# Shared MLP of the first half in blocks of 512 moving tokens, and own buffers for the last output tiles

## The edit

Of the shared MLP's first half, one unit is now a block of 4 tiles (512 tokens) by 128 hidden columns, 16 units in all. Weights are stationary and 512 tokens of `x_T` move, so that the hidden values come out transposed. The transposed x of all 16 tiles is kept from scoring. Gate/up of unit u is followed by the down products of unit u-1, which add up in four PSUM banks. The splits of the experts' gate and up weights go in the order 0, 7, 1, 2, 4, 3, 5, 6, all on ScalarE and VectorE, each expert from a raw buffer of its own; expert e's products wait for e + 3 splits. The 8 chunks of the routing's one-hot products run in units 5 to 8, all added up in PSUM. At the end, the last 16 output tiles have a buffer each (`last_z`), the gathers take their rows from `pos` directly, and the result is written over `last_x`.

```diff
-    R_CHUNKS = (2, 1, 1)
+    R_CHUNKS = (8, 1, 1)
-    KEPT = 2 * XB
+    KEPT = HALF
+    SPLIT_ORDER = (0, 7, 1, 2, 4, 3, 5, 6)
+    GU_AHEAD = 3
+    UNITS = KEPT // XB * KC
+    ROUTE_STEPS = {1: 0, 2: 1, 3: 2, 4: 3, 10: 5}
+    HOT_FROM, HOTS = 5, TOP * NT // CHUNK // 2
+    HI_STEPS = {6: 0, 7: 7, 10: 1, 13: 2}
+    LO_STEPS = {9: 0, 10: 7, 11: 1, 14: 2}
...
+            def b_gate_up(u, n):
+                if n == 0 and u:
+                    pe.wait_ge(s_max_done, u)
+                if n == 1 and u:
+                    pe.wait_ge(s_hid_done, u)
+                block, m = u // KC, u % KC
+                product(ps_gu[n], lambda l, c: sh_w[:, n, l, c, m * P:(m + 1) * P],
+                        lambda r, c: x_T[:, block, r, c, :], KC).then_inc(s_gu_done, 1)
...
+            def b_down(u):
+                block, m = u // KC, u % KC
+                pe.wait_ge(s_hT_hi, u + 1)
+                pe.wait_ge(s_hT_lo, u + 1)
+                for t in range(XB):
+                    if m == 0 and block:
+                        pe.wait_ge(s_p_copied, (block - 1) * XB + t + 1)
+                    for n, (l, r) in enumerate(PASSES):
+                        ins = pe.matmul(ps_p[t], rows_T[:, u % 2, l, t, :], sh_w[:, 2, r, m, :],
+                                        start=m + n == 0, stop=m == KC - 1 and n == len(PASSES) - 1)
...
-                pe.wait_ge(gu_lo, e + 1)
+                pe.wait_ge(gu_lo, e + GU_AHEAD)
...
+            for u in range(UNITS):                       # VectorE
+                dve.wait_ge(s_leak_done, u + 1)
+                tt(b_leak[:, :], b_leak[:, :], ps_gu[0], ALU.max).then_inc(s_max_done, 1)
+                if u == 0:
+                    split_shared(0, [2])
+                if HOT_FROM <= u < HOT_FROM + HOTS:
+                    hots(0, 2 * (u - HOT_FROM))
+                dve.wait_ge(s_max_done, u + 1)
+                dve.wait_ge(s_gu_done, 2 * u + 2)
+                tt(b_hid[:, :], b_leak[:, :], ps_gu[1], ALU.mult).then_inc(s_hid_done, 1)
+                dve.wait_ge(s_hT_hi, u + 1)
+                tt(rows_T[:, u % 2, 1, :, :].rearrange("p c n -> p (c n)"), b_hid[:, :],
+                   rows_T[:, u % 2, 0, :, :].rearrange("p c n -> p (c n)").bitcast(F32),
+                   ALU.subtract).then_inc(s_hT_lo, 1)
+                if u in ROUTE_STEPS:
+                    route(0, ROUTE_STEPS[u])
+                if HOT_FROM <= u < HOT_FROM + HOTS:
+                    hots(0, 2 * (u - HOT_FROM) + 1)
+                if u in LO_STEPS:
+                    gu_low(LO_STEPS[u])
...
+            gu_low(4)
             rows_lo(0, 0, 0)
...
+            gu_low(3)
+            rows_lo(0, 1, 1)
+            gu_low(5)
+            gu_low(6, counts=GU_AHEAD)
...
-            run(pool, lambda f, b: gather_z(2, f, b), HALF, NT - FD, FD)
-            for f in range(NT - FD, NT):
-                gather_z(2, f, f % FD, last=f == NT - 1)
+            for j in range(HALF):
+                for k in range(TOP):
+                    gather_by(pos[2][:, k, j:j + 1], last_z[:, j, k, :], ffn_out[1], last_gathered[j])
...
+                stt(out=last_z[:, j, 0, :], in0=last_z[:, j, 0, :], scalar=share[2][:, 0, j:j + 1],
+                    in1=last_x[:, j, :], op0=ALU.mult, op1=ALU.add).then_inc(f_half, 1)
+                dve.wait_ge(f_half, HALF + j + 1)
+                stt(out=last_x[:, j, :], in0=last_z[:, j, 1, :], scalar=share[2][:, 1, j:j + 1],
+                    in1=last_z[:, j, 0, :], op0=ALU.mult, op1=ALU.add).then_inc(f_done, 1)
```

More of the change, by code:

```diff
@@ L68, in moe_kernel @@
     XBUF = 4
-    KEPT = 2 * XB
-    X_ORDER = tuple(range(2, XBLOCKS)) + (0, 1)
+    KEPT = HALF
+    X_ORDER = tuple(range(KEPT // XB, XBLOCKS)) + tuple(range(KEPT // XB))
+    XKEEP = KEPT // XB
     FD = 4
@@ L74, in moe_kernel @@
     EARLY = 4
+    SPLIT_ORDER = (0, 7, 1, 2, 4, 3, 5, 6)
+    GU_AHEAD = 3
+    GU_ALL = E - 1 + GU_AHEAD
     LAST_DEAD = 2
@@ L166, in moe_kernel @@
         hid = sb("hid", [P, M], F32)
+        hid_T_at = cursor[0]
         hid_T = sb("hid_T", [P, 2, MC, P], F32R)
+        until(nc.sbuf_usable_end)
+        at(leak_at)
+        b_leak = sb("b_leak", [P, XB * P], F32)
+        until(hid_T_at)
+        at(hid_T_at)
+        b_hid = sb("b_hid", [P, XB * P], F32)
         until(nc.sbuf_usable_end)
@@ L234, in moe_kernel, with raw_at @@
         until(work_at)
-        at(shared_at)
-        late_raw = [sb(f"late_raw{e}", [P, KC, 2 * M], F32) for e in range(EARLY, E - 1)]
+        gu_raw = {}
+        def raw_at(e, offset):
+            at(offset)
+            gu_raw[e] = sb(f"gu_raw{e}", [P, KC, 2 * M], F32)
+        for e in (0, 1, 2, 7):
+            raw_at(e, big_at + e * W_EXPERT + W_EXPERT // 2)
+        raw_at(3, down_at + 3 * W_EXPERT // 2)
+        until(shared_at)
+        for e in (4, 5, 6):
+            raw_at(e, shared_at + (e - EARLY) * W_EXPERT // 2)
         until(work_at)
-        at(spare_at + W_EXPERT // 2)
-        late_raw.append(sb("late_raw_own", [P, KC, 2 * M], F32))
-        until(down_at)
         at(shared_at)
@@ L367, in moe_kernel @@
         gu_loaded = sems("gu_loaded", 2)
-        late_loaded = x_loaded[:E - EARLY]
+        raw_loaded = {e: (x_loaded[e % 4], 16 * (XBLOCKS // XBUF) + 32 * (1 + e // 4)) for e in (0, 1, 2, 4, 5, 6)}
+        raw_loaded[3] = gu_loaded[0], 32
+        raw_loaded[7] = gu_loaded[1], 32
         gu_hi = sem("gu_hi")
@@ L446, in all_turns @@
             return 16 * ((count + depth - 1 - buf) // depth)
+        last_gathered = gathered[0] + gathered[1] + gathered[2] + c_gathered + f_gathered
+        last_before = ([all_turns(R_SLOTS[0], b) for b in range(2)]
+                       + [all_turns(R_SLOTS[n], b, ROWS_RING) for n in (1, 2) for b in range(ROWS_RING)]
+                       + [TOP * all_turns(HALF, b) for b in range(2)]
+                       + [TOP * all_turns(HALF, b, FD) for b in range(FD)])
         def run(eng, step, first, last, by):
@@ L457, in moe_kernel, with splits_before @@
         NS = R_SLOTS[0]
[L460 to L463, removed]
+        UNITS = KEPT // XB * KC
[3 more added lines that the diff above has]
+        LO_STEPS = {9: 0, 10: 7, 11: 1, 14: 2}
+        def splits_before(e):
+            return SPLIT_ORDER.index(e)
         Y_STEPS = HALF // 2
@@ L548, in store_p, with load_raw @@
                 sp.dma_start(p_rows[bass.ds(j * P, P), :], res[:, b, :]).then_inc(p_stored[b], 16)
[L551 to L558, removed]
+            def load_raw(e):
                 for n, w in enumerate((w_gate, w_up)):
-                    sp.dma_start(late_raw[e - EARLY][:, :, n * M:(n + 1) * M],
-                                 w[e].rearrange("(k p) m -> p k m", p=P)).then_inc(late_loaded[e - EARLY], 16)
-            run(sp, lambda j, b: store_p(j - 4, b), 4, EARLY_LOOP, 2)
+                    sp.dma_start(gu_raw[e][:, :, n * M:(n + 1) * M],
+                                 w[e].rearrange("(k p) m -> p k m", p=P)).then_inc(raw_loaded[e][0], 16)
+            sp.wait_ge(x_turned, NT)
+            load_raw(3)
             sp.wait_ge(x_scored, XBLOCKS)
[L565 to L569, removed]
-                    sp.wait_ge(routed[0], 1)
[L571 to L574, removed]
+            load_raw(7)
+            for b in range(KEPT // XB):
+                if b < 3:
+                    sp.wait_ge(s_gu_done, 2 * KC * (b + 1))
+                    load_raw(b)
+                for t in range(XB):
+                    store_p(b * XB + t, t % 2)
+                if b == 1:
+                    sp.wait_ge(routed[0], 1)
+                    for e in (4, 5):
+                        sp.wait_ge(gu_hi, splits_before(e - 4) + 1)
+                        load_raw(e)
+                if b == 2:
+                    sp.wait_ge(gu_hi, splits_before(2) + 1)
+                    load_raw(6)
             def store_slots(n, dram, s, b):
@@ L736, in _, with load_down @@
                                channel_multiplier=lanes).then_inc(iota_ready, 1)
[L739 to L755, removed]
+            def load_down(n):
                 part = slice(n * E // DOWN_LOADS, (n + 1) * E // DOWN_LOADS)
-                pool.wait_ge(s_turned, HALF - KEPT - 2 * (DOWN_LOADS - 1 - n))
                 pool.dma_start(down_w[:, part, :, :].rearrange("p e k h -> p (e k) h"),
                                w_down[part].rearrange("e (k p) h -> p (e k) h", p=P)).then_inc(down_loaded, 16)
+            pool.wait_ge(x_turned, NT)
+            for n in range(DOWN_LOADS - 1):
+                load_down(n)
             def gather_by(column, dst, src, done):
@@ L903, in _ @@
                 gather_ffn(2, s, s % ROWS_RING, last=s == NF - 1)
-            pool.wait_ge(f_done, HALF - FD + 1)
-            copy_token_cols(2, 0, HALF % 4, f_col_copied)
             for b in range(2):
                 pool.wait_ge(res_stored[2][b], all_turns(NF, b))
-            run(pool, lambda f, b: gather_z(2, f, b), HALF, NT - FD, FD)
-            for f in range(NT - FD, NT):
```

(188 more changed lines are left out.)

119 lines of the change are left out of this document (36 added, 83 removed).

## The computation

```python
logits = (x @ wt.T + repeat(g @ wg.T)) / 2
topk_w, topk_idx = top_k(softmax(logits), 2)         # weights normalised
y_all = (leaky(x @ w_gate[e]) * (x @ w_up[e])) @ w_down[e]      # 512 -> 256 -> 512
p = leaky(x @ sw_gate) * (x @ sw_up) @ sw_down       # shared MLP, 512 -> 512 -> 512
y = sum_k(topk_w[k] * y_all[topk_idx[k]]) + p
topw, sel = top_k(y @ Wg.T, 2); topw = softmax(topw)
out = x + sum_k(topw[k] * (y @ We[sel[k]].T + be[sel[k]]))
```

## Where the time went without the edit

| what | value |
|---|---|
| median of three runs | 1138.05 us (1129.35 to 1139.12) |
| the profiled execution: its own time, its span | 1136.27 us, 1134.5 us |
| TensorE matmul busy | 1030.5 us (91%) |
| VectorE busy | 669.9 us (59%) |
| ScalarE busy | 394.3 us (35%) |
| GpSimd busy | 352.5 us (31%) |
| share of the chain that ended last | TensorE 82%, VectorE 7%, DMA 4%, issue 3% |
| stretch 48 to 236 us | TensorE 169.75 us busy, VectorE 104.81, ScalarE 48.28, mean granted clock 0.93 |
| stretch 1085 to 1134.5 us | TensorE 0 us busy, VectorE 23.16, GpSimd 31.14, DMA share 0.76 |

### One profiled run, no edit

The page is one execution under the profiler, slowest core; times in us unless marked ns, Lnnn a source line. Parts: engine busy times, 40 slices in busy tenths (PEclk is TensorE's granted clock), DMA queues, the critical chain, the costliest instruction groups (busy, mean ns, idle before and its releaser), DMA issues.

```text
span 1134.5 us, 20343 instructions
## 1 busy us (share of the span) xinstructions
PE 1030.5 (91%) x5242; PEld 837.3 (74%) x5243; DVE 669.9 (59%) x1150; ACT 394.3 (35%) x739; POOL 352.5 (31%) x523
## 2 busy tenths in 40 slices
PE   7999979989999999999989999999799999999800
PEld 5677858767877887787858888888687887888600
DVE  5669633366666666666666554676556544666434
ACT  4412312355555555555563222332311111111100
POOL 0104120132222222222206541212333335777175
PEclk9998989989999999999999999999999999999955
DMA  8502253325334334334428884543754457999787
GB/s 316 186 19 93 75 176 130 111 66 182 98 108 111 98 105 111 98 105 111 110 89 282 302 273 126 158 144 114 236 159 143 152 164 238 315 326 316 262 259 228
DMA packets 96375, 189.95 MB, mean 167 GB/s; under 512 B 10232, under 2 KB 30712, under 8 KB 96200
## 3 DMA queue, kind: packets, MB, share of 16 engines
q1 hardware_dynamic: 69912, 104.65, 26.2%
q0 software_dynamic: 24400, 81.02, 25.9%
q10 hardware_dynamic: 2016, 3.67, 1.0%
HBM read 129.27 MB, written 60.03 MB: 167 GB/s over the span
## 4 chain that ended last, share of the span: by engine, by line
PE 82%; DVE 7%; DMA 4%; issue 3%; ACT 1%; POOL 1%; SPq 0%; POOLq 0%; DVEq 0%; ACTq 0%
PE ps_gu L1000 33%; PE ps_o L1000 24%; PE ps_o L1113 9%; PE ps_xT L919 5%; PE ps_hT L919 3%; PE ps_gu L919 2%; DMA fin_z<-ffn_slots,token_col 2%; PE ps_yT L919 2%; PE ps_r L1157 1%; POOL fin_z L763 1%; PE ps_o L948 1%; PE ps_yT L1157 1%; PE ps_yT L1188 1%; DVE r_hot_lo L1790 1%; DMA rows<-in_x 1%
## 5 line engine op out<-in xcount | busy, mean ns | idle before, releaser
L1000 PE MATMUL ps_o<-ffn_w,rows_T 128*128 x936 | 237.3, 403 | 2.8 <-DVE rows_T L1809 1.7
L1000 PE MATMUL ps_gu<-gu_w,rows_T 128*128 x852 | 219.1, 406 | 0.3 <-issue 0.2
L1000 PEld LDWEIGHTS ps_o<-ffn_w,rows_T 128*128 128x128 f32 x936 | 170.7, 189 | 39.2 <-issue 3.9
L1000 PEld LDWEIGHTS ps_gu<-gu_w,rows_T 128*128 128x128 f32 x852 | 157.5, 190 | 39.7 <-issue 7.8
L1000 PE MATMUL ps_gu<-sh_w,rows_T 128*128 128x512 f32 x576 | 149.0, 409 | 0.8 <-DVE s_hid L1825 0.8
L1874 DVE TENSOR_TENSOR down_hl<-down_w,down_hl 128x512 fp32r<-128x512 f32 x142 | 98.3, 693 | 69.3 <-ACT down_hl L1332 69.3
L770 POOL COPY cols<-idx 128x1 uint32 (+1 forms) x149 | 28.6, 192 | 327.5 <-PE ps_xT L919 282.4
L1000 PEld LDWEIGHTS ps_gu<-sh_w,rows_T 128*128 128x128 f32 x576 | 108.1, 194 | 24.0 <-issue 1.1
L1113 PE MATMUL ps_o<-down_hl,hid_T 128*128 128x512 f32 x426 | 118.7, 414 | 3.4 <-DVE down_hl L1874 3.3
L1332 ACT ACTIVATE rows_T<-ps_xT 128x512 fp32r<-128x512 f32 x134 | 79.4, 592 | 111.0 <-PE ps_xT L919 111.0
L1998 DVE TENSOR_TENSOR res<-ps_o,bias 128x512 f32<-128x512 f32 x78 | 53.9, 691 | 89.2 <-PE ps_o L1000 75.5
(11 more groups left out here) (182 smaller groups left out, 1288.5 us busy)
## 6 DMA issues: line engine op xcount, KB each, us to landing
ffn_slots<-res SPq DMA_DIRECT2D x78, 256.0 KB, 2.3
cond_slots<-res SPq DMA_DIRECT2D x71, 256.0 KB, 3.7
x_in<-in_x SPq DMA_DIRECT2D x8, 1024.0 KB, 7.5
we_raw<-in_L_ffn_We SPq DMA_DIRECT2D x32, 256.0 KB, 4.5
out<-fin_o SPq DMA_DIRECT2D x32, 256.0 KB, 4.1
p_rows<-res SPq DMA_DIRECT2D x16, 256.0 KB, 2.0
down_w<-in_L_cond_w_down POOLq DMA_DIRECT2D x4, 1024.0 KB, 6.3
c_p<-p_rows SPq DMA_DIRECT2D x16, 256.0 KB, 4.9
```

The costliest lines, as they stand in the source:

```text
L1000: ins = pe.matmul(dst, lhs(l, c), rhs(r, c), start=n == 0, stop=n == len(steps) - 1)
```

## On the chip

Change in run time: -2.7%.

The changed kernel took 1105.3 us (median of four runs, 1105.21 to 1106.1), the kernel before 1135.63 us on the same count. The ratio is 0.9733, with a 95% interval of 0.9697 to 0.9769: faster by 2.3 to 3.0%.

The account below looks back on a forecast made before the run. The prediction took TensorE's path to bound the rewritten stretch. 34 us less there and 4 us at the end made -38 us on 1138, or 1100 us; it put the likeliest at 1102 us, range 1089 to 1119 us.

Parts of the forecast that it names:

- The products stay 134 us: Shared MLP, first 16 tiles: 16 tiles of 36 products take 134 us at either tiling, as the number of 512-column products stays.
- TensorE bounds the stretch: Shared MLP, first 16 tiles: the stretch that the change rewrites was said to run on TensorE's path; no size given.
- The other terms of the new stage: Added to the shared MLP's 134 us: 9 us index products, 2 cold start, 4 where VectorE's routing holds TensorE.
- 34 us less in the stretch: From shared MLP start to first expert's products, by the prediction's count: 188 us before, 154 us after, 34 us less.
- 5 us at the hand-over: Between the shared MLP's first 16 tiles and the experts: 5 us added to the new stretch.
- 4 us at the end: Last 32 gathers: own buffers drop the column copies and waits for free buffers, gaining 4 us; the gathers' own pace stays.
- GpSimd stops subtracting beside VectorE: Weight splits before the experts: named against VectorE's four splits more, with no size given.
- The slower case: Shared MLP units: one leak and one hidden buffer chain the engines, 3.5 us lost in each of 16, 1156 us; slower 0.03.

## Looking back

### Why the prediction was right, and where a term was off

The main cause of the outcome: while the first 16 tiles go through the shared MLP, TensorE had waits, slower products behind some of them, and transposes between its products, and the change removed most of these. That stage fell from 176.1 to 145.9 us, with the same 576 products of 512 columns: 11.7 us less of waits, 8.2 us less for the products, 9.3 us less of transposes, 1.9 us less of index products, and 1.0 us of scoring products more. With three edits on the kernel before that leave its tiling alone (x loaded one step earlier, GpSimd's subtractions moved to VectorE, own output buffers), 1137.34 us became 1117.72, a ratio of 0.9835 (0.9798 to 0.9873), of the 0.9733 of the whole change. So about 60% of the gain, between 48 and 76%, is waits, the slower products behind them and the tail. The rest came with the tiling and the kept x: of 14.4 us less in the stage, 8.9 us are transposes, 3.2 us waits, 2.2 us faster products and 0.9 us index products, less 1.0 us of scoring products.

- **The products stay 134 us.** Right: 24 take 5.45 us and 12 take 2.80 us at the new tiling when dense, 132 us for 16 units; in the trace all 576 took 135.1 us, and 143.3 us before.
- **TensorE bounds the stretch, so transposes count in full.** Right: eight more in each of the 16 units took 12.9 us and lengthened the changed kernel's stage by 11.7 us; its wait for VectorE took up 0.9 us.
- **The other terms of the new stage** were 9 us of index products, 2 for a cold start and 4 where VectorE holds TensorE. The index products took 6.5 us (eight sets of 0.81). The cold start did not come where it was expected: the first 12 products took 2.94 us where a dense 12 take 2.73. This varies between executions, as with the old stage and x loaded earlier the first 24 took 5.74 us where the others had 7.36 to 7.38. Slower products came behind the wait for VectorE instead, 1.7 us (7.15 us for 24, 5.45 when dense), and that wait was 2.5 us. Scoring products and the first transposes for the experts, 1.8 us, had no term. To the first expert product 149 us were predicted and 145.9 measured.
- **34 us less in the stretch: the step that was mis-sized.** The old stretch was counted to the chain's row at 236.6 us, which is the third expert slot's first product; the new sum had no term for the two slots before it, which take some 7.5 us of TensorE. Between like points the stretch fell from 188.1 us (48.50 to 236.62) to 161.8 us (47.15 to 208.91), 26.4 us, and with the earlier start of 1.3 us, 27.7. The new stretch was 161.8 us and not 154.
- **5 us at the hand-over.** Too small: TensorE waited 6.50 us, and its next 12 products took 4.87 instead of about 3 us. The splits of experts 3, 5 and 6 no longer stood on the path as before, but GpSimd held the third gather behind its wait for one of them. With that gather issued first, the wait fell to 2.9 us, but the 12 products behind it stayed slow (5.13 us), and 1102.83 us can't be told from the changed kernel's 1105.3: the splits themselves came next.
- **4 us at the end.** Right: 60.5 us from TensorE's last product to the end became 55.7. Put alone into the kernel before, that part measured a ratio of 0.9946 (0.9908 to 0.9985), and its own stretch 56.0 us. Over all profiles that stretch is 60.5 to 62.9 us with the ring of buffers and 55.0 to 56.0 us with own ones.
- **GpSimd stops subtracting beside VectorE.** This was named as an offset to VectorE's extra splits, without a price. With the four subtractions moved to VectorE and nothing else the kernel before took 2.5 to 6.9 us less: GpSimd's 4.6 us subtraction had stretched VectorE instructions of 0.76 to 1.22 us to 4.3 to 5.0 us.
- **A loss not foreseen**: the 71 expert slots take 353.5 us instead of 350.5. All three profiled kernels with the change have 353.5 to 353.7 us there, all five without it 349.7 to 350.5. Its cause wasn't tested.
- **The slower case**, in which one leak buffer and one hidden buffer chain the engines together, did not come: the changed kernel's stage has one wait, of 2.48 us. There the routing's scan of 3 us ran on VectorE, ahead of TensorE's next products.

36 us were predicted, from a sum of 38, and 30.3 us measured. The trace's 30.1 us come out of the sum so: 6.3 us less in the stretch (27.7 for 34), 3.0 us lost in the slots and 1.4 behind them (a part that varies by 9 us between the profiled kernels), 2.0 us gained in the third slot, whose 12 products took 5.05 us before and are dense now, and 0.8 us more at the end. The total was so near because errors of both signs met.

### What to carry to other kernels

When a stretch of the chain is costed anew, fix both ends at the same piece of work before and after, by slot and operation, or the new sum lacks what lies between. Where the bottleneck engine is 90% busy, list its idle times one by one with what ended them: here three small edits, two for such waits and one for the tail, carried about 60% of what the whole change brought. Look also for the wait that comes next. Loading x earlier freed its 6 us in full, but of the 6.5 us for the third slot's rows the trace gave back 2.8, as the weight splits stood right behind.

### What the runs showed of the hardware

- The same wait at the same place has no fixed price. Behind 1.50 us of idle time, 24 products took 8.11 us in one execution at a mean granted clock of 0.74 (over 13 us), and 5.75 us at 1.00 in an execution of a kernel that differs only in its tail. With x loaded earlier the same place gave 7.35 us at 0.87 (after the window its length, then busy us and instructions of TensorE's matmuls and weight loads, VectorE, ScalarE and GpSimd, then granted clock, DMA share and GB/s):

```profile
97.20:110.20 13.00, 11.26 (x52) 9.21 (x51) 12.86 (x14) 3.49 (x4) 7.31 (x5) 0.87 0.54 179
```

The Trainium skill, "TensorE: Matmul & The Clock Gate", section "What's actually happening", calls the number of cold matmuls from a kernel's start run-variable; these profiles show the same in the middle of a kernel.
- Four runs of the changed kernel lay within 0.9 us (1105.21 to 1106.1), twenty of the kernel before within 10 us (1132.34 to 1142.29). The fastest of the twenty had the highest mean granted clock, 0.964, and the slowest the lowest, 0.952. That the clock causes the spread was not tested, nor that fewer waits narrow it: the two altered forms of the changed kernel spread over 4.4 and 6.4 us.
- Stationary weights with 512 moving tokens run at the pace of stationary tokens with 512 moving weight columns. From start to start 24 products take 5.45 us in the changed kernel. Before they take 5.44 us in a tile whose transposed x was kept, and 5.69 us in one that was loaded again, a difference whose cause was not looked for:

```profile
72.58 5.61 PE L1000 MATMUL ps_gu<-sh_w,x_T 128*128 128x512 f32 x24
78.02 0.60 PE L919 MATMUL ps_hT<-ident,s_hid 128*128 128x128 f32 x4
...
178.59 5.86 PE L1000 MATMUL ps_gu<-sh_w,rows_T 128*128 128x512 f32 x24
184.28 0.60 PE L919 MATMUL ps_hT<-ident,s_hid 128*128 128x128 f32 x4
```
